# Second feed-forward product: weight loads ahead of the last residual stores, and buffers of their own for its last 28 weight chunks and last 12 outputs

## The edit

The SP queue loads the first four chunks of w2 when the output projection is done, ahead of the last three residual stores. Chunks 100 to 127 get a place of their own (w2big, 14 loads of 512 KB) where w1 stood, loaded when the last W1 tile is done. The last 12 sums get tiles of their own (xt) where hidA stood; `res` is loaded into them between the loads of w2big, and ScalarE's queue stores them. In the first and last chunk of each group, and over the last four chunks of all, the matmuls go bank by bank, and each finished bank has its signal; in the last group VectorE adds `res` to a bank right after taking it out. The scaling of b2 by 256 moves from the start of the block to step 36.

```diff
+        w2big = at("w2big", W1A, [128, 28 * 1024], BF16)
+        xt = [at("xt%d" % i, QT + 2048 * i, [128, 512], F32) for i in range(12)]
+        TAIL = 100
...
-                for u in range(32):
+                for u in range(29):
+                    r_store(u)
                     if u + 2 < 32:
                         x_load(u + 2)
                 sync.wait_ge(s_w2b, 16 * 16)
                 sync.wait_ge(f_womm, 32)
-                for c in range(128):
+                w2_load(0)
+                w2_load(1)
+                w2_load(2)
+                w2_load(3)
+                r_store(29)
+                x_load(31)
+                r_store(30)
+                r_store(31)
+                for c in range(4, TAIL):
+                    w2_load(c)
+                    if c == 10:
                         sync.wait_ge(f_rst[0], 16 * 16)
                         sync.wait_ge(f_rst[1], 16 * 16)
-                    if c % 16 == 10:
+                    if c % 16 == 10 and c < 80:
                         r_load(4 * (c // 16))
                         r_load(4 * (c // 16) + 1)
-                    if c >= 16 and c % 16 == 6:
+                    if 16 <= c < 96 and c % 16 == 6:
...
-                o_store(28)
-                r_load(30)
-                o_store(29)
-                r_load(31)
-                o_store(30)
-                o_store(31)
+                sync.wait_ge(f_w1mm, NG)
+                for k in range(14):
+                    c = TAIL + 2 * k
+                    dh, j = (c // 16) % 2, c % 16
+                    sync.dma_start(out=w2big[:, 2 * k * 1024:(2 * k + 2) * 1024].rearrange("p (a n) -> p a n", a=4),
+                                   in_=w2b[j * 256:(j + 2) * 256, dh * 512:(dh + 1) * 512].rearrange(
+                                       "(a p) n -> p a n", p=128)).then_inc(f_w2big[k], 16)
+                    if k == 1:
+                        sync.wait_ge(f_w2mm, 96)
+                    if k >= 1 and k % 4 == 1 and k < 12:
+                        for e in range(k - 1, k + 3):
+                            sync.dma_start(out=xt[e][:], in_=res[out_of(20 + e)]).then_inc(f_xtld[e], 16)
...
             def _(pe):
+                        if c >= 125:
+                            continue
...
+                        if c == 124:
+                            pe.wait_ge(f_w2big[13], 16)
                             for r in range(4):
+                                for fc in range(24, 32):
+                                    ins = step(r, fc, 112 + fc // 2)
+                                if r < 3:
+                                    ins.then_inc(f_bank, 1)
+                            ins.then_inc(f_w2mm, 4)
+                        elif j == 0 or j == 15:
+                            for r in range(4):
+                                if j == 0 and grp > 0:
                                     pe.wait_ge(f_yo, 4 * (grp - 1) + r + 1)
+                                for a in range(2):
+                                    ins = step(r, 2 * j + a, c)
+                                if j == 15 and r < 3:
+                                    ins.then_inc(f_bank, 1)
+                            ins.then_inc(f_w2mm, 1)
...
             def _(v):
-                v.wait_ge(s_b2, 16)
-                vraw.step(v.tensor_scalar(b2b[:], b2b[:], 256.0, None, ALU.mult))
...
+                            if grp == 7:
+                                out_sum(e)
...
+                    if st == 36:
+                        v.wait_ge(s_b2, 16)
+                        vraw.step(v.tensor_scalar(b2b[:], b2b[:], 256.0, None, ALU.mult))
...
             def _(a):
+                for e in range(20, 32):
+                    a.wait_ge(f_out, e + 1)
+                    a.dma_start(out=out[out_of(e)], in_=xt[e - 20][:]).then_inc(f_xtst, 16)
+                a.wait_ge(f_xtst, 16 * 12)
```

More of the change, by code:

```diff
@@ L185, in build_nc @@
         f_ost = [sem("f_ost0"), sem("f_ost1")]
+        f_bank = sem("f_bank")
+        f_w2big = [sem("f_w2big%d" % i) for i in range(14)]
+        f_xtld = [sem("f_xtld%d" % i) for i in range(12)]
+        f_xtst = sem("f_xtst")
         vraw, graw, araw = Raw(v_raw), Raw(g_raw), Raw(a_raw)
@@ L744, in build_nc, with w2_of, sum_tile, out_of @@
         ix = [at("ix%d" % i, FB + 7168 * i + 6144, [128, 512], I16) for i in range(3)]
+        w2big = at("w2big", W1A, [128, 28 * 1024], BF16)
+        xt = [at("xt%d" % i, QT + 2048 * i, [128, 512], F32) for i in range(12)]
         NG = FC * NSEC
+        TAIL = 100
+        def w2_of(c):
+            return w2t[:, (c % 4) * 1024:(c % 4 + 1) * 1024] if c < TAIL else \
+                w2big[:, (c - TAIL) * 1024:(c - TAIL + 1) * 1024]
+        def sum_tile(e):
+            return xe[e % 2] if e < 20 else xt[e - 20]
+        def out_of(e):
+            tt, dh = 4 * (e // 8) + e % 4, (e // 4) % 2
+            return slice(tt * 128, (tt + 1) * 128), slice(dh * 512, (dh + 1) * 512)
         def ps2(r):
@@ L770, in r_load, with r_store @@
                         sync.wait_ge(f_ost[e % 2], 16 * (e // 2))
-                    tt, dh = 4 * (e // 8) + e % 4, (e // 4) % 2
-                    sync.dma_start(out=xe[e % 2][:], in_=res[rows(tt), dh * 512:(dh + 1) * 512]
-                                   ).then_inc(f_rld[e % 2], 16)
+                    sync.dma_start(out=xe[e % 2][:], in_=res[out_of(e)]).then_inc(f_rld[e % 2], 16)
                 def o_store(e):
-                    tt, dh = 4 * (e // 8) + e % 4, (e // 4) % 2
                     sync.wait_ge(f_out, e + 1)
[L778 to L783, removed]
-                for u in range(32):
+                    sync.dma_start(out=out[out_of(e)], in_=xe[e % 2][:]).then_inc(f_ost[e % 2], 16)
+                def r_store(u):
                     sync.wait_ge(f_r, u + 1)
@@ L787, in _, with w2_load @@
                                    ).then_inc(f_rst[u % 2], 16)
[L788 to L791, removed]
-                for c in range(128):
+                def w2_load(c):
                     if c >= 4:
@@ L798, in _ @@
                                        "(a p) n -> p a n", p=128)).then_inc(f_w2ld[c % 4], 16)
-                    if c == 0:
+                x_load(0)
+                x_load(1)
+                sync.dma_start(out=b2b[:], in_=b2r).then_inc(s_b2, 16)
+                for u in range(29):
+                    r_store(u)
+                    if u + 2 < 32:
+                        x_load(u + 2)
+                sync.wait_ge(s_w2b, 16 * 16)
+                sync.wait_ge(f_womm, 32)
+                w2_load(0)
[9 more added lines that the diff above has]
+                    if c == 10:
                         sync.wait_ge(f_rst[0], 16 * 16)
                         sync.wait_ge(f_rst[1], 16 * 16)
-                    if c % 16 == 10:
+                    if c % 16 == 10 and c < 80:
                         r_load(4 * (c // 16))
                         r_load(4 * (c // 16) + 1)
-                    if c >= 16 and c % 16 == 6:
+                    if 16 <= c < 96 and c % 16 == 6:
                         e = 4 * (c // 16 - 1)
@@ L810, in _ @@
                         r_load(e + 3)
-                    if c >= 16 and c % 16 == 7:
+                    if 16 <= c < 96 and c % 16 == 7:
                         e = 4 * (c // 16 - 1)
@@ L814, in _ @@
                         o_store(e + 3)
-                o_store(28)
-                r_load(30)
-                o_store(29)
-                r_load(31)
-                o_store(30)
-                o_store(31)
-                sync.wait_ge(f_ost[0], 16 * 16)
-                sync.wait_ge(f_ost[1], 16 * 16)
+                sync.wait_ge(f_w1mm, NG)
[10 more added lines that the diff above has]
+                            sync.dma_start(out=xt[e][:], in_=res[out_of(20 + e)]).then_inc(f_xtld[e], 16)
+                sync.wait_ge(f_ost[0], 16 * 10)
+                sync.wait_ge(f_ost[1], 16 * 10)
             @blk.tensor
@@ L849, in _ @@
                         c = FC * (s - 1) + i
-                        grp, j = c // 16, i % 16
-                        pe.wait_ge(f_w2ld[c % 4], 16 * (c // 4 + 1))
-                        pe.wait_ge(f_hid, min(FC * (s - 1) + 2 * j + 2, NG))
-                        for a in range(2):
-                            fc = 2 * j + a
-                            for r in range(4):
-                                if fc == 0 and grp > 0:
-                                    pe.wait_ge(f_yo, 4 * (grp - 1) + r + 1)
-                                ins = pe.matmul(ps2(r), hid[(s - 1) % 2][:, (31 - fc) * 512 + r * 128:(31 - fc) * 512 + (r + 1) * 128],
-                                                w2t[:, (c % 4) * 1024 + a * 512:(c % 4) * 1024 + (a + 1) * 512],
-                                                start=(fc == 0), stop=(fc == FC - 1))
@@ L861, in _, with step @@
-                        ins.then_inc(f_w2mm, 1)
+                        grp, j = c // 16, c % 16
+                        if c >= 125:
```

(42 more changed lines are left out.)

## The program it belongs to

```python
xn = _layernorm(x)
# attention over 17 neighbours, 16 heads:
#   a = silu(attn(xn) @ Wout)
# feed-forward with a piecewise-linear GELU on fixed-point values:
h = float2fix(xn @ w1 + b1)           # multiples of 1/256
h = float2fix(pwlin_gelu_basic(h))
f = float2fix(h @ w2 + b2)
x = x + a + f
```

## Baseline

| what | us |
|---|---|
| time, median of 3 runs | 1001.83 |
| profiled execution, its own time | 1011.09 |
| its span, slowest core (core 2) | 1009.5 |
| spans of the 8 cores | 987.8 to 1009.5 |
| TensorE matmuls busy, whole span | 793.4 (79%) |
| VectorE busy | 732.9 (73%) |
| TensorE busy from 920 to 960 us | 29.79 of 40 |
| VectorE busy from 920 to 960 us | 5.07 of 40 |
| granted TensorE clock from 920 to 960, 960 to 985, 985 to 1010 us | 0.91, 0.80, 0.78 |
| bytes moved, mean over the span | 112 GB/s |

### One profiled run, no edit

How to read it: one execution, slowest core, us unless ns; L and a number is a source line. 1 busy time by engine, 2 the same in 40 slices (tenths; PEclk the granted TensorE clock), 3 DMA queues, 4 the chain that set the end, 5 groups by cost and what they waited for, 6 DMA issues and landing times.

```text
span 1009.5 us, 17878 instructions; the slowest of 8 cores (987.8 to 1009.5 us)
## 1 busy us (share of the span) xinstructions
PE 793.4 (79%) x5740; PEld 384.5 (38%) x5808; DVE 732.9 (73%) x965; ACT 563.4 (56%) x817; POOL 347.9 (34%) x263
## 2 busy tenths in 40 slices
PE   1879888889235667678885999989899898995863
PEld 0334444444234552223332444434344343442321
DVE  3494788888498954488995888988989898893102
ACT  1587788888545654446663665655656565571000
POOL 1140233333575404275564333333334333340000
PEclk9999999999655558799997999999999999998977
DMA  8953333422498319933333322425243242523553
GB/s 180 186 88 101 98 102 87 105 66 56 81 142 153 75 50 158 163 128 126 121 120 126 94 85 87 136 61 160 70 130 101 83 137 63 156 75 103 166 167 94
DMA packets 81179, 113.09 MB, mean 112 GB/s; under 512 B 7968, under 2 KB 57120, under 8 KB 80832
## 3 DMA queue, kind: packets, MB, share of 16 engines
q1 hardware_dynamic: 64720, 86.63, 27.7%
q0 software_dynamic: 15072, 25.23, 16.8%
q10 hardware_dynamic: 1296, 0.09, 0.1%
HBM read 116.15 MB, written 29.39 MB: 144 GB/s over the span
## 4 chain that ended last, share of the span: by engine, by line
DVE 18%; PE 17%; DMA 14%; issue 7%; ACT 3%; DVEq 1%; SPq 1%; POOL 1%; ACTq 0%; POOLq 0%
PE PA L858 9%; DVE ghi L868 6%; DMA out<-xe 6%; PE PB L835 5%; DVE hq L902 4%; DVE hm L909 4%; DMA res<-xe 3%; PE PT L845 3%; DMA xe<-res 3%; ACT ghi L947 1%; DVE yo L896 1%; DMA w2t<-w2b 1%; DVE att L916 1%; ACT att L953 1%; DMA b2b<-b2r 1%
## 5 line engine op out<-in xcount | busy, mean ns | idle before, releaser
L969 POOL TENSOR_TENSOR ghi<-ghi,glo 128x512 f32<-128x512 f32 x128 | 172.7, 1349 | 287.7 <-ACT ghi L947 287.7
L835 PE MATMUL PB<-xnT,w1t 128*128 128x512 bf16 x1003 | 247.2, 388 | 5.4 <-DVE hq L902 2.1
L929 ACT ACTIVATE ix<-hq 128x512 int16<-128x512 int32 x128 | 80.6, 630 | 216.1 <-DVE hq L902 216.0
L835 PEld LDWEIGHTS PB<-xnT,w1t 128*128 128x128 bf16 x1024 | 102.1, 100 | 133.7 <-issue 20.5
L868 DVE SCALAR_TENSOR_TENSOR ghi<-hm,ghi 128x512 f32<-128x512 f32 x128 | 139.3, 1088 | 13.3 <-POOL ghi L969 13.3
L858 PE MATMUL PA<-w2t,hidB 128*128 128x512 bf16 x500 | 125.5, 398 | 29.6 <-DMA w2t<-w2b 16.7
L858 PE MATMUL PA<-w2t,hidA 128*128 128x512 bf16 x502 | 124.2, 386 | 19.0 <-DMA w2t<-w2b 10.7
L323 POOL TENSOR_TENSOR sv<-sv,bmean 128x1024 f32<-128x1024 f32 (+1 forms) x33 | 62.0, 1895 | 180.9 <-DVE bvar L370 180.9
L902 DVE TENSOR_SCALAR hq<-PB,b1s 128x512 int32<-128x512 f32 x128 | 95.5, 746 | 30.1 <-PE PB L835 29.8
L872 DVE SCALAR_TENSOR_TENSOR yq<-glo,ghi 128x512 int32<-128x512 f32 x128 | 90.5, 707 | 13.7 <-DVE hm L909 0.5
L909 DVE SCALAR_TENSOR_TENSOR hm<-ix,hq 128x512 f32<-128x512 int16 x128 | 95.8, 748 | 1.5 <-ACT ix L929 1.5
(11 more groups left out here) (105 smaller groups left out, 1058.0 us busy)
## 6 DMA issues: line engine op xcount, KB each, us to landing
w2t<-w2b SPq DMA_DIRECT2D x128, 256.0 KB, 2.9
xr<-xm SPq DMA_DIRECT2D x16, 512.0 KB, 7.9
w2b<-w POOLq DMA_DIRECT2D x16, 512.0 KB, 6.6
w1t<-w POOLq DMA_DIRECT2D x8, 1024.0 KB, 19.1
xe<-xm SPq DMA_DIRECT2D x32, 256.0 KB, 2.9
res<-xe SPq DMA_DIRECT2D x32, 256.0 KB, 2.2
xe<-res SPq DMA_DIRECT2D x32, 256.0 KB, 4.7
out<-xe SPq DMA_DIRECT2D x32, 256.0 KB, 3.4
```

The source lines that it names most:

```text
L835: ins = pe.matmul(ps1(g), w1t[:, (i // 4) * 4096 + kc * 512 + (i % 4) * 128:(i // 4) * 4096 + kc * 512 + (i % 4 + 1) * 128], xnT[:, kc * T ...
L929: a.activation(ix[g % 3][:], hq[g % 3][:], AF.Copy, bias=-63.0 / 128.0, scale=1.0 / 64.0).then_inc(f_ix, 1)
L969: gp.tensor_tensor(ghi[g % 3][:], ghi[g % 3][:], glo[g % 3][:], ALU.subtract).then_inc(f_dg, 1)
```

## Timing with the edit

New time over old: 0.950, so faster.

The changed kernel takes 954.56 us (median of four runs, 949.83 to 956.25), against 1002.87 us for the kernel before in the same session. The ratio is 0.950, 95% interval 0.945 to 0.955: 48 us faster. In three of the runs behind the experiments the cores of one die showed a lower granted clock and the time was 5 to 8% longer; the times and ratios here leave those three out.

What follows compares the result with a forecast made beforehand. Three stretches on the path that sets the end change; VectorE's GELU chain between them keeps its pace. Gains 10 + 2 + 22 + 11 + 3 = 48 us give 954 us; forecast 953, 8 times in 10 between 943 and 966.

Steps and rivals of the forecast that it cites:

- The chunks that stand alone: Last 32 w2 chunks, 256 matmuls: 81 us where 57 are needed; loads that wait for no store or buffer save 22 us.
- The end: From 994.40 to 1009.5 us: 15.1 us of evictions, sums, loads and stores shrink to 4 us, so 11 us go.
- The switch to section 1: From section 0: TensorE's 10.67 us wait for the first W2 chunk, queued behind residual stores, almost all goes: about 10 us.
- b2: Block's start: the wait for b2 frees some 4 us, but stores and loads behind it are slow; 2 us counted.
- The group ends: Five earlier group ends: the new bank order gives about 0.65 us each, 3 us in all.
- The way to the other side: Tail: last w2, `res` and stores flow at only the mean 112 GB/s, 121 us, ending near 1,008 us; no chance given.

## Afterwards

### Why the prediction was right

I forecast 953 us from terms that add up to 48 us (10 and 2 at the start, 22 in the chunks that stand alone, 11 at the end, 3 at the group ends), and the kernel took 954.56 us against 1002.87, a ratio of 0.950 (0.945 to 0.955).

The main cause is the last part, from the last W1 matmul to the end: the median core spends 67.4 us there instead of 99.9. With only that part put back as it was (w2 through four buffers, outputs through two, all on one in-order queue) the kernel took 986.7 us, a ratio to before of 0.979 (0.974 to 0.984); 29 of the 48 us are gone. Term by term:

- **The chunks that stand alone, 22 us forecast.** I had said that w2 waits there behind stores and for buffers, and that TensorE would run through once it does not. The stretch went from 84.1 to 62.8 us (median over the cores), 21.3 less. With the part put back the stretch was 81.1 us, and TensorE's waits for w2 in it came to 11.1 to 15.1 us a core (13.7 in four waits on core 0, the two big ones behind some 8 us in which the queue issued no w2 load because it stood at a store and a load of `res`); with the change there is none, and 224 matmuls took 48.88 us. When the outputs had their own tiles, early loads of `res` and another queue, while w2 stayed in four buffers but for its last four chunks, the stretch was 68.8 us: of the 18.3 us that the put-back part lost here, about two thirds are the outputs' side and a third the room for w2. How much is the tiles and how much the other queue was not tried. The Trainium skill, "DMA: Bandwidth & Descriptors", section "Issuing engines are not separate DMA queues", says that transfers started from several engines share the same DMA engines and that this saves only the time to initiate them, usually small. Here what was saved was not that time (0.3 to 0.4 us an issue) but the waits that stand in a queue in program order.
- **The end, 11 us forecast.** One eviction, one sum and one store instead of a chain of two buffers: 15.8 to 4.6 us, 11.2 less. The put-back part brought 10.0 of it back.
- **The switch to section 1, 10 us forecast, and b2, 2.** With only the first w2 loads behind the residual stores again, the first W2 matmul came 8.8 us later, and the stretch behind it took 1.3 us more: TensorE paces what follows, so nothing was caught up. In the run's time this alone is not clear of noise (ratio to before 0.957, 0.951 to 0.964, against 0.945 to 0.955). The same kernel, whose start differs from before by the b2 scaling alone, puts that at 1.9 us.
- **The group ends, 3 us forecast: the term that was mis-sized.** I counted only 0.65 us per group end on TensorE, without a row for it, and said that VectorE's chain between would keep its pace. The first figure is about right: the first output store behind a group's end leaves 0.6 us sooner where the clock stays up (10.7 against 11.3 us after the eviction began). But the chain did not keep its pace: the middle stretch fell from 291.7 to 283.8 us on the median core, and with the old bank order back at those ends, and nothing else, it was 290.7. The five group ends are worth about 7 us there, more than twice what I gave them. VectorE's waits for `res` and for W1 tiles, as the mean of the eight cores, were 23.4 us before, 20.2 with the old order in the changed kernel and 7.4 with the new. A TensorE that is sooner past a group's end lets the in-order queue reach the output stores sooner, and more of the loads of `res` behind them come in time. Most of it seems to be the clock: TensorE's granted clock fell at 16 of 40 group ends with the old order back and at 8 with the new, and each fall goes with an estimated 4 us of the stretch (the three cores with two falls each have 289.7 to 292.5 us, the other five 280.6 to 283.9). That I had not counted at all. In the run's time this term is not shown by itself (0.953, 0.948 to 0.958, with the old order back), and the slowest core gained less: 296.9 to 292.5 us from the slowest core of before to that of after, which is one of the three.
- **The way to the other side,** that the last w2, `res` and stores flow at the mean 112 GB/s and end near 1,008 us, did not come. (That time does not follow from its own terms: 908 + 121 us, less the 15 gained until then, is 1,014.) On the slowest core the first 28 us of that stretch moved 293 GB/s with all eight cores at work. The Trainium skill, "HBM Reference", section "Specifications (TRN2)", gives about 358 GB/s as a core's share. The mean of these 28 us stays under it, though pieces of 0.7 us within them reach 405 GB/s; that the share set the pace is shown by no run here.

The stretches add up to 52.7 us, and the timed gain is 48. The profiled execution of before was itself 8 us over its median (1011.09 against 1002.87 us), and the slowest core, not the median one, sets the time; the terms were sized on the slowest core of that execution. From that core to the slowest one after, the parts gave 12.6 us at the start (12 forecast), 4.4 in the middle (3), 26.1 in the chunks that stand alone (22) and 11.1 at the end (11): 54 us, not 48. That the sum came out within 2 us of the measured time is partly luck: it fell some 6 us short on the execution it was sized on, which was 8 us longer than the median run.

### What to carry to other kernels

Look in one in-order queue for loads that stand behind stores and behind loads that need those stores' buffers: the idle time of the engine that waits for the load, and a gap between issues as long as a store's landing, give the size. Space that has died (here w1's and the first hidden buffer) can take the last loads and outputs out of their rings, and an earlier load at a switch is worth its whole wait if the engine that waited paces what follows. When a matmul order shortens a stop, follow what the next stores and loads wait for before you size it; the stop itself was a fraction of its worth here.

### What was not expected

The traffic of the tail did not hold TensorE up: 318 GB/s for 20 us on core 3 of the changed kernel, when none of the 40 equal slices (25 us each) of the kernel before was over 186.

```profile
900.00:920.00 20.00, 20.00 (x93) 8.81 (x91) 1.97 (x4) 0.00 (x0) 0.00 (x0) 1.00 1.03 318
```

In it TensorE was busy all 20.00 us at a granted clock of 1.00, its upper level of 2.4 GHz. The figure before the last is the busy share of the core's DMA engines, 1.03: they had no idle time left in this stretch.

Short stops of TensorE can cost more than their length. On core 3 of the changed kernel a stop of 2.25 us at a group's end was followed by eight matmuls in 3.32 us and eight in 2.23, at a granted clock of 0.68. A stop of 2.26 us at a later group's end on the same core left the clock at 1.00:

```profile
830.56 2.38 PE L895 MATMUL PA<-w2t,hidA 128*128 128x512 bf16 x8 [2.26 <-DVE yo L959]
832.78 1.89 PE L870 MATMUL PB<-xnT,w1t 128*128 128x512 bf16 x8
```

The first eight take 2.38 us at full speed because they go bank by bank behind four evictions; so the fall of the clock cost TensorE 1.3 us beside the stop, and the stretch lost more than that, because the next stores and loads started later. The Trainium skill, "TensorE: Matmul & The Clock Gate", section "What's actually happening", says that the slow level is the default and activity releases it. The trace agrees: with the last part put back, the first eight matmuls after a wait of 5.87 us for w2 took 3.57 us at a granted clock of 0.50, and the piece of 118 that followed ran at 1.00. Why the same stop left the clock up at some group ends and not at others was not tried.
